# Projections, attention core and output projection of a layer joined into one program per engine

## The edit

Everything from the projections to the output projection of a layer becomes one program for each engine. Four PSUM banks (three of the scores, one of the output) are handed round the projections' results; the other four are the maxima's. The working buffers of the projections lie in buffers of the core. ScalarE writes the first bf16 part itself, beside the full-precision copy. While the second sequence is projected, the first sequence's head 0 and 1 are loaded, and from chunk 5 on three of the first 44 maxima pairs are put in at each of four places of a chunk. The loads that the scores alone need have a semaphore of their own. Output weights and the first sequence's four chunks are fetched in the last head's step, and the biases are added ahead of the products. Branches under `shares` are not taken (it is None in both layers).

```diff
+class Units:        # numbers the results t0 t1 q0 q1 (lat) k0 k1 v0 v1 of all chunks in TensorE's order
+    def bank(self, chunk, name):
+        return self.n(chunk, name) % 4
...
+def attention_layer(nc, resid, stats, ident, w, w_out, b_out, alibi, scale, tag, shares=None):
...
+        banks = ps_s + [ps_o]
...
+        EARLY = KT * QB // MW + AHEAD * QB // MW
+        FROM, STEP = CH + 1, 3
+        def early_pairs(n, place):
+            first = ((n - FROM) * 4 + place) * STEP
+            return range(min(EARLY, max(0, first)), min(EARLY, max(0, first + STEP)))
...
 SyncE
+            for n in range(CHUNKS):
+                if n == CH:
+                    for x in range(2):
+                        sp.wait_ge(stored[x], 48 * CH)
+                    load(Head(0, 0))
+                for x in range(2):
+                    store(x, n)
+                if n == CH:
+                    load(Head(0, 1))
+            for x in range(2):
+                sp.wait_ge(stored[x], 48 * CHUNKS)
+            sp.wait_ge(rows_normed, CHUNKS)
+            load(Head(0, 2))
+            place_max(Head(0, 0))
...
+                if h.n == heads - 1:      # in the loop over heads
+                    sp.wait_ge(scored, (heads - 2) * NB)
+                    for k in range(HALVES):
+                        sp.dma_start(wo[:, k, :], w_out[k * 128:(k + 1) * 128, :]).then_inc(wo_in, 16)
+                    sp.dma_start(bo, b_out.unsqueeze(0).to_broadcast([128, DIM])).then_inc(wo_in, 16)
+                    for s in range(2):
+                        sp.wait_ge(kept[s], 16 * QB * (heads // 4 + 1))
+                    for n in range(CH):
+                        fetch_chunk(n)
...
 TensorE
-            with pe.Fori(0, BATCH) as b:
+            turn(0)
+            for n in range(CHUNKS):
+                halves = [rows_t[n % 2][:, k, :] for k in range(HALVES)]
+                turned(n)
+                if n == 0:
+                    pe.wait_ge(wq_in, 16 * HALVES * (2 if latent else 1))
+                project(n, "q", wq, halves)
+                maxima(early_pairs(n, 0))
...
+                if n < CHUNKS - 1:
+                    turn(n + 1)
+                maxima(early_pairs(n, 1))
...
+                project(n, "k", wk, [lat] if latent else halves)
+                maxima(early_pairs(n, 2))
...
+                maxima(early_pairs(n, 3))
+            maxima(late_pairs())
...
+            every_head(pe, step)
+            times_v(Head(0, heads - 1), KT - 1)
+            for n in range(CHUNKS):
+                project_out(n)
...
 ScalarE
+            def copy_out_qk(x, n):
+                if n:
+                    act.wait_ge(split[x], n * 3)
+                    act.wait_ge(stored[x], n * 48)
+                for f in range(HALVES):
+                    bank, out = wait_filled(n, f"{'qk'[x]}{f}")
...
+                        nc.scalar.copy(whole[x][:, f, :], bank[:])
+                        nc.scalar.copy(part(x, 0)[:, f, :], bank[:]).then_inc(out, 1)
...
 VectorE
-                    return nc.vector.tensor_copy(parts[x][:, 0, :, :], whole[x][:])
...
+            for n in range(CHUNKS):
+                maxima(early_pairs(n, 0))
+                split_rest(0, n)
+                maxima(early_pairs(n, 1))
...
+                maxima(early_pairs(n, 2))
+                split_rest(1, n)
+                maxima(early_pairs(n, 3))
+                if n < CHUNKS - 2:
+                    norm_rows(n + 2)
+                if latent:
+                    keep_values(n)
+            maxima(late_pairs())
...
+            every_head(dve, step)
+            dve.wait_ge(wo_in, 16 * (HALVES + 1))
+            for n in range(CHUNKS):
+                add_bias(n)
+            add_out(0)
+            invert(Head(0, heads - 1))
+            for n in range(1, CHUNKS):
+                add_out(n)
```

More of the change, by code:

```diff
@@ L1094, in alibi_rows, with __init__, n, round @@
     return bits
-def attention_layer(nc, resid, stats, ident, w, w_out, b_out, alibi, scale, tag):
+class Units:
+    def __init__(self, latent):
+        self.names = ["q0", "q1"] + (["lat"] if latent else []) + ["k0", "k1", "v0", "v1"]
+        self.chunks = TILES // CHUNK
+    def n(self, chunk, name):
+        if name[0] == "t":
+            if chunk == 0:
+                return int(name[1])
+            return 2 + (chunk - 1) * (len(self.names) + 2) + (len(self.names) - 4) + int(name[1])
+        at = self.names.index(name)
+        late = at >= len(self.names) - 4 and chunk < self.chunks - 1
+        return 2 + chunk * (len(self.names) + 2) + at + (2 if late else 0)
+    def bank(self, chunk, name):
+        return self.n(chunk, name) % 4
+    def round(self, chunk, name):
+        return self.n(chunk, name) // 4 + 1
+    def all(self):
+        return 2 + self.chunks * (len(self.names) + 2) - 2
+    def rounds(self, bank):
+        return (self.all() - bank + 3) // 4
+def attention_layer(nc, resid, stats, ident, w, w_out, b_out, alibi, scale, tag, shares=None):
     shape = (3, PAIRS, HEAD_DIM, SEQ)
@@ L1102, in attention_layer @@
     attended = nc.dram_tensor(f"{tag}_attended", (PAIRS, HEAD_DIM, SEQ), F32).ap()
-    sums_d = nc.dram_tensor(f"{tag}_sums", (PAIRS, SEQ), F32).ap()
-    inv_d = nc.dram_tensor(f"{tag}_inv", (PAIRS, SEQ), F32).ap()
+    sums_d = nc.dram_tensor(f"{tag}_all_sums", (PAIRS, SEQ), F32).ap()
+    inv_d = nc.dram_tensor(f"{tag}_all_inv", (PAIRS, SEQ), F32).ap()
+    bias_rows = None if alibi is None else (alibi[0].bitcast(BF16), alibi[1].bitcast(BF16))
+    heads = PAIRS
     with ExitStack() as ctx:
-        sb, _, _ = alloc(nc, ctx, tag)
+        sb, pm, sem = alloc(nc, ctx, tag)
@@ L1107, in attention_layer @@
         values = sb("values", [128, PAIRS, SEQ // 128, HEAD_DIM], F32)
         mean, rstd = sb("mean", [128, TILES], F32), sb("rstd", [128, TILES], F32)
-        norm_stats(nc, stats, mean, rstd, tag + "n")
-        project_qkv(nc, resid, mean, rstd, ident, parts_q, parts_k, values, w, tag + "p")
-        rows = None if alibi is None else (alibi[0].bitcast(BF16), alibi[1].bitcast(BF16))
-        attention_core(nc, parts_q, parts_k, values, sums_d, inv_d, attended, rows, scale, PAIRS, tag + "c")
@@ L1113, in attention_layer @@
-        project_out(nc, resid, stats, attended, w_out, b_out, tag + "o")
+        if shares is None:
+            norm_stats(nc, stats, mean, rstd, tag + "n")
+        KT = SEQ // 128
+        QB = SEQ // 512
+        NB = QB * KT
+        AHEAD = 6
+        PROBS = 16
+        BIAS = 6 if bias_rows else 0
+        KX = 3 * HEAD_DIM
+        KX_ALL = KX + BIAS
+        KS = KX_ALL + 3 * HEAD_DIM
+        KM = KS + 3
+        LOADS_MAX = 9 + (4 if bias_rows else 0)
+        LOADS = 5
+        PLACES = 3
@@ new lines, in attention_layer @@
+        SPLITS = 5
+        MW = 2
+        NM = NB // MW
+        latent = "latent" in w
+        KD = LATENT if latent else 128
+        KN = 1 if latent else HALVES
+        CH = TILES // CHUNK // BATCH
+        CHUNKS = CH * BATCH
+        units = Units(latent)
+        q_rows = [sb(f"q_rows{s}", [128, SEQ], BF16) for s in range(4)]
+        k_rows = [sb(f"k_rows{s}", [128, SEQ], BF16) for s in range(4)]
+        low_half = [sb(f"low_half{s}", [128, SEQ + SEQ // 2], BF16) for s in range(4)]
@@ new lines, in attention_layer @@
+        v_ones = [sb(f"v_ones{s}", [128, KT, 32], F32) for s in range(4)]
+        probs = sb("probs", [128, PROBS, 512], F32)
+        out_t = [sb(f"out_t{s}", [128, 512], F32) for s in range(2)]
+        out_n = [sb(f"out_n{s}", [128, 512], F32) for s in range(2)]
+        spread = sb("spread", [128, 512], F32)
+        sums = sb("sums", [128, KT], F32)
+        inv = sb("inv", [128, KT], F32)
+        tile_max = sb("tile_max", [128, 2, KT, QB // MW], F32)
+        row_max = sb("row_max", [128, KT], F32)
@@ new lines, in attention_layer @@
+        rest = sb("rest", [128, KT], F32)
+        rest2 = sb("rest2", [128, KT], F32)
+        zero = sb("zero", [128, KT], F32)
+        max_parts = [sb(f"max_parts{s}", [128, 3, KT], BF16) for s in range(2)]
+        split_of = lambda t: t.rearrange("p (k d) -> p k d", k=HALVES)
+        rows = [probs[:, 2 * s:2 * s + 2, :].rearrange("p a (j d) -> p (a j) d", d=DIM) for s in range(2)]
+        rows_t = [probs[:, 4 + 2 * s:6 + 2 * s, :] for s in range(2)]
+        whole = [probs[:, 8 + 2 * x:10 + 2 * x, :] for x in range(2)]
@@ new lines, in attention_layer @@
+        left = [probs[:, 12 + 2 * x:14 + 2 * x, :] for x in range(2)]
+        wq = split_of(out_t[0][:])
+        wk = out_t[1][0:KD, 0:KN * DIM].rearrange("p (k d) -> p k d", k=KN)
+        wv = out_n[0][0:KD, 0:KN * DIM].rearrange("p (k d) -> p k d", k=KN)
+        if latent:
+            wl = spread[:, 0:HALVES * LATENT].rearrange("p (k d) -> p k d", k=HALVES)
+            bias_qk = spread[:, 128:128 + 2 * HALVES].rearrange("p (x f) -> p x f", x=2)
+            bias_l = spread[0:LATENT, 132:133]
+            bias_v = spread[:, 256:512]
+            lat = out_n[1][0:LATENT, :]
```

(138 more changed lines are left out.)

984 lines of the change are left out of this document (420 added, 564 removed).

## The computation

```python
def attn(x):                     # x = layernorm(h), (2, 2048, 256)
    q = (x @ Wq + bq).reshape(B, S, H, Dh)
    latent = x @ Wl + bl         # layer A; layer B projects x straight to k and v, without biases
    k = (latent @ Wk + bk).reshape(B, S, H, Dh)
    v = (latent @ Wv + bv).reshape(B, S, H, Dh)
    scores = einsum('bihd,bjhd->bhij', q, k) * SCALE      # layer B: + ALiBi
    out = einsum('bhij,bjhd->bihd', softmax(scores), v).reshape(B, S, D)
    return out @ Wo + bo
h = embed(ids)
h = h + attn_A(layernorm(h));  h = h + experts(layernorm(h))
h = h + attn_B(layernorm(h));  h = h + fp4_mlp(layernorm(h))
```

## Baseline

| | before |
|---|---|
| median of 3 runs | 4510.43 us |
| profiled execution, time / span | 4508.47 / 4506.7 us |
| TensorE busy | 4060.3 us (90%) |
| VectorE busy | 3269.1 us (73%) |
| ScalarE busy | 2668.8 us (59%) |
| mean granted TensorE clock | 0.942 of full speed |

### Its profile

The page is one execution under the profiler, slowest core; times in us unless marked ns, Lnnn a source line. Parts: engine busy times, 40 slices in busy tenths (PEclk is TensorE's granted clock), DMA queues, the critical chain, the costliest instruction groups (busy, mean ns, idle before and its releaser), DMA issues. The chain is left out here.

```text
span 4506.7 us, 89140 instructions
## 1 busy us (share of the span) xinstructions
PE 4060.3 (90%) x34580; PEld 1907.0 (42%) x34580; DVE 3269.1 (73%) x3951; ACT 2668.8 (59%) x5088; POOL 421.7 (9%) x785
## 2 busy tenths in 40 slices
PE   7589999999999966999999175999999999997798
PEld 5223333333333255888888141333333333333565
DVE  6699999999999545222222367999999999992998
ACT  3258888888888811333333021888888888884111
POOL 3000000000000001111111400000000000000000
PEclk9779999999999975999999686999999999998999
DMA  3311111111111022444444232111111111101000
GB/s 105 112 31 37 34 42 40 35 37 42 38 33 41 13 82 77 169 170 172 175 168 152 69 101 70 31 43 43 39 36 44 41 38 40 44 22 50 9 14 15
DMA packets 171768, 287.99 MB, mean 64 GB/s; under 512 B 74451, under 2 KB 127526, under 8 KB 166438
## 3 DMA queue, kind: packets, MB, share of 16 engines
q1 hardware_dynamic: 156950, 156.47, 11.6%
q0 software_dynamic: 14480, 126.79, 7.9%
HBM read 229.13 MB, written 53.22 MB: 63 GB/s over the span
## 5 line engine op out<-in xcount | busy, mean ns | idle before, releaser
L452 DVE TENSOR_REDUCE Bc_tile_max<-Bc_ps_max 128x1 f32<-128x1024 f32 x1024 | 1204.5, 1220 | 127.4 <-PE Bc_ps_max L366 100.8
L452 DVE TENSOR_REDUCE Ac_tile_max<-Ac_ps_max 128x1 f32<-128x1024 f32 x1024 | 1204.4, 1220 | 126.1 <-PE Ac_ps_max L366 99.7
L430 ACT ACTIVATE Bc_probs<-Bc_ps_s 128x512 f32<-128x512 f32 x2048 | 1110.5, 596 | 269.8 <-PE Bc_ps_s L383 247.7
L430 ACT ACTIVATE Ac_probs<-Ac_ps_s 128x512 f32<-128x512 f32 x2048 | 1110.5, 596 | 269.8 <-PE Ac_ps_s L383 247.7
L383 PE MATMUL Ac_ps_s<-Ac_q_rows,Ac_k_rows 99*32 99x512 bf16 x8192 | 628.6, 382 | 9.0 <-ACT Ac_probs L430 9.0
L383 PE MATMUL Bc_ps_s<-Bc_q_rows,Bc_k_rows 105*32 105x512 bf16 x8192 | 628.1, 382 | 9.1 <-ACT Bc_probs L430 9.1
L1545 DVE SCALAR_TENSOR_TENSOR Me_prod<-Me_ps_h,Me_wts,Me_gated 128x256 f32<-128x256 f32 (+1 forms) x273 | 132.4, 485 | 572.7 <-ACT Me_gated L1516 554.0
L394 PE MATMUL Ac_ps_o<-Ac_probs,Ac_v_ones 128*32 128x512 f32 x4096 | 533.0, 595 | 10.2 <-ACT Ac_out_t L436 7.4
L394 PE MATMUL Bc_ps_o<-Bc_probs,Bc_v_ones 128*32 128x512 f32 x4096 | 532.7, 595 | 10.2 <-ACT Bc_out_t L436 7.4
L1484 PE MATMUL Me_ps_h<-Me_rows_t,Me_wts 128*128 128x256 f32 (+1 forms) x2028 | 446.4, 380 | 7.0 <-DMA Me_wts<-in_experts,Me_which 7.0
L364 PE MATMUL Ac_ps_max<-Ac_k_rows,Ac_q_rows 48*128 48x512 bf16 x1024 | 406.0, 441 | 49.7 <-DMA Ac_low_half<-A_parts_k 27.8
(11 more groups left out here) (290 smaller groups left out, 3305.4 us busy)
## 6 DMA issues: line engine op xcount, KB each, us to landing
M_slot_out<-Me_outs SPq DMA_DIRECT2D x39, 256.0 KB
Ac_q_rows<-A_parts_q SPq DMA_DIRECT2D x128, 64.0 KB
Ac_k_rows<-A_parts_k SPq DMA_DIRECT2D x64, 128.0 KB
Ac_spread<-A_inv SPq DMA_DIRECT2D x128, 64.0 KB, 2.0
Bc_q_rows<-B_parts_q SPq DMA_DIRECT2D x128, 64.0 KB
Bc_k_rows<-B_parts_k SPq DMA_DIRECT2D x64, 128.0 KB
Bc_spread<-B_inv SPq DMA_DIRECT2D x128, 64.0 KB, 2.0
A_parts_q<-Ap_partsq SPq DMA_DIRECT2D x24, 256.0 KB, 2.4
```

Of the source, the lines that this page charges most:

```text
L430: nc.scalar.activation(probs[n % PROBS][:], ps_s[bank_turn(h, n) % 3][:], ACT.Exp, scale=scale).then_inc(exp_done, 1)
L452: nc.vector.tensor_reduce(tile_max[:, h.slot % 2, n // QB, n % QB // MW:n % QB // MW + 1], ps_max[p % 2][:].rearrange("p a n -> p (a n)"), ...
```

## Timing with the edit

Faster: a run takes 1.5% less time than it did.

The changed kernel takes 4444.32 us (median of 4 runs, 4440.19 to 4445.85) against 4509.59 us before, a ratio of 0.9853 with a 95% interval of 0.9835 to 0.987: 65 us or 1.5% less. The profiled execution has a span of 4442.8 us (before 4506.7) and a mean clock of 0.95 (before 0.942).

The account below looks back on a forecast made before the run. The core loop being untouched, gains come at its edges, with VectorE nearly setting the projections' pace: 29 us in front and 25 behind make 54 us a layer, 108 in two, for 4,402 us; predicted 4,405 us, range 4,360 to 4,450.

Parts of the forecast that it names:

- 25 us in a layer: Behind the core: last store of a head to last statistics falls from 51 us to about 26, saving 25 us.
- 29 us in each layer: In front of the core: scores start near 239 us instead of about 268 us, 29 us saved.
- Five plain chunks at 11.5 us: Projections before the core: five chunks without maxima reductions take 11.5 us each, within the 157 us to the first scores.
- The 3 us that it expected ahead of it: Start of the layer: 3 us won because only the first weights are waited for.
- Three chunks at 26 us: Last three projection chunks: 36 of 44 reductions go there, 25 us each, 26 with slower matmuls.
- some 6 us: In front of the core: stores queued behind the head loads cost some 6 us.
- 15 us for the last stores, loads and maxima: Between the last projection chunk and the first scores: 15 us for the last stores, loads and maxima.
- The second layer counted like the first: Both layers: 54 us saved in a layer, taken as 108 us in two, for 4,402 us.
- One cast of 0.69 us for each of 16 pieces: Projections: one cast of 0.69 us saved for each of 16 pieces where VectorE sets the pace.
- little of the 50 us would be hidden: First 44 maxima reductions, 50 us on VectorE: 36 go into three chunks with little room, so little is hidden.
- The rival: Cores: later loads or buffers make each of 64 heads 2 us longer, adding 128 us, about 4,530 us; slower 0.06.

## Afterwards

### Why the prediction of 4,405 us had the direction right and counted some 40 us too many

**The main cause.** The kernel became 65 us faster, and two thirds of that come from the end of each layer. The stage from the last exponential to the next part took 64.6 and 65.3 us and takes 42.6 us in both layers, 45 us saved. With the first sequence's rows fetched late again, and so no output projection beside the last head's sums, the kernel took 4464.8 us and the stages 53.3 and 53.7 us: this overlap is worth 11 us in a layer. The rest of the 22 us is, by the traces, the seam between programs with its weight loads (10.9 us from store to first matmul before, 7.3 us with the late fetch) and the bias additions done ahead (eight chunks in 26.8 instead of 34.4 us). The prediction gave this stage 25 us in a layer, 51 us down to 26 from the last head's store on; 22.0 and 22.7 were saved. From the store on it does take 26 us. What the prediction left out is that the store comes 3.3 us later after the last exponential (15.4 instead of 12.1 us), as the last head's inversion waits behind the first output sum; with the rows fetched late and the inversion first it came after 12.2 us.

**The front of a layer was the step that failed.** The prediction counted 29 us in each layer; 17.6 us were saved in A and 8.2 us in B (11.6 in a second profile of the same kernel). Its sum runs from the first transpose to the first scores: 57.5 us for five plain chunks, 84 us for three chunks of 26 with 12 reductions each and 6 us for stores behind head loads, and 15 us for the rest, 157 us. The traces give 170.0 us in A and 172.1 in B:

| | forecast | layer A | layer B |
|---|---|---|---|
| first transpose to the last split of chunk 4 | 57.5 | 65.5 | 61.8 |
| from there to the end of the 36th reduction | 84 | 84.8 | 90.9 |
| from there to the first exponential | 15 | 19.7 | 19.4 |

- *Five plain chunks at 11.5 us.* The first takes 18.3 us in A and 17.0 in B from its first transpose to its last split; the four behind it are 11.8 and 11.2 us apart. The sum put this start at nothing. The 3 us that it expected ahead of it did come: the first q is copied out at 88.5 us, before at 92.1.
- *Three chunks at 26 us, and "some 6 us" for stores queued behind head loads.* Both terms held in A: late chunks are 26.5 and 26.7 us apart, and with the head loads issued by GpSimd chunk 5 took 21.9 us instead of 28.1, the stage before the core 6.5 us less, and the kernel 4433.15 us, 8 to 11 us less. ScalarE had waited 13.39 us for one store, but only 6 of them were on the path. In B the late chunks took 28.2 and 28.0 us and chunk 5 31.2.
- *"15 us for the last stores, loads and maxima".* The transfers of the first head's maxima stood behind 14 loads for a head that is needed much later. Issued ahead of them, the stage before A's core fell by 6.9 us and the kernel to 4432.54 us, 9 to 12 us less. No row of the kernel before gave this term.
- *The second layer counted like the first.* The prediction read no row of it. Its front took 188.9 us before, 7.7 less than A's, so that much less could be saved; and TensorE was the limit of its chunks (busy 22.00 of 22 us, chunks 11.2 us apart), which may be why its late chunks cost more; no run shows that.
- *"One cast of 0.69 us for each of 16 pieces" where VectorE sets the pace.* It saved nothing: first-sequence chunks are 11.8 us apart in A, before 11.6, and 11.2 in B in both kernels, although VectorE's share fell from 20.66 of 24 us to 36.04 of 48. ScalarE now makes that part, so its copy of k takes 2.4 us instead of 1.3, and VectorE waits for it 3.0 us a chunk instead of 1.3. The forecast's own row had TensorE busier (10.66 us) than VectorE (10.38 of 12).

More than half of what the front of A gained, and nearly all of B's, is a gain that the prediction does not name, though its sum has it by counting eight chunks without a gap: the loop over sequences stood still at its turn. Before, q was copied out at 125.3 and then at 147.9 us, and the two chunks around the turn took 32.8 us in A where two others take 23.1, and 30.1 instead of 22.4 in B; unrolled, they have no such gap. That is 9.7 us in A and 7.7 in B.

**The interleaving of the first 36 reductions with the projections hides next to nothing.** The prediction said that little of the 50 us would be hidden, and that held. With all 44 pairs behind the last chunk the kernel took 4430.05 us, 11 to 14 us less, and with the head loads out of SyncE's queue the difference is 19 us (4433.15 against 4413.77 us). But most of this is the order of issue once more: with the reductions in one piece at the end, the transfers of the maxima run behind them, and from the 44th reduction to the first exponential it takes 2.7 us instead of 9 to 11, 14.7 of the 19 us in the two layers. Where both kernels were free of it, interleaved with the maxima's transfers first and not interleaved, they took 4432.54 and 4430.05 us. The interleaving by itself, up to the 44th reduction, saves 3.4 and 1.7 us in A (with and without the loads in SyncE's queue) and costs 0 to 3 and 5.6 us in B, of 41 us of reductions that it moves. A late chunk of A takes 26.5 us, 14.7 more than one without reductions, and 12 reductions one after the other are 13.6 us. Not that VectorE is full: it is busy for 80% of such a chunk in A and 70% in B. In the trace TensorE waits 3.63 us for a reduction that stands behind the split of q, and VectorE 3.57 us for scores that stand behind a projection, and the clock granted to TensorE falls from 1.00 to 0.70 in A. That the two pairs of banks and the one order of work on each engine make these waits is read from the trace; no run had more banks or another placing, and what the clock takes was not separated.

**The rival did not come.** Later loads or shared buffers could have made each of 64 heads longer. The cores took 1319.8 and 1320.4 us, before 1320.8 and 1319.8.

**Taken for unchanged.** The experts and the MLP, whose code is the same, took 3.8 and 2.3 us more, and so they did in every kernel with the common program (958.0 to 958.6 and 325.8 to 327.0 us, before 954.2 and 324.4 in the one profile of it). Of the 3.8 us, 1.8 lie in the loop of 64 steps that fills the slots of the experts with tokens: there steps start 0.54 us apart in both kernels, but with the common program from the ninth step on every eighth gap is 0.88 instead of 0.79 us and the one halfway between is 0.65 instead of 0.54, alike in two profiles. The long loop over the experts' blocks is unchanged. What makes these gaps stays open.

**How near it was.** 4444.3 us lie 6 us below the upper end of the range of 4,360 to 4,450, and nearly all that missed is on one side, so no large errors cancelled. The gain is 1.5%; if a kernel within 2% counts as the same, the outcome is the one that the prediction gave 0.03 and not the "faster" that it gave 0.91.

### What to carry to other kernels

Work put between other work to hide it needs an idle engine at the moment at which it comes, and not on average: here VectorE was idle for 20 to 30% of a late chunk, and of 41 us of reductions put there less than 4 were hidden; in the trace each of the two engines waits for the other, which is behind a piece of the other work. When such work is moved forward, look at what it used to cover: here transfers that had run behind the reductions came into the open and took back more than was won. When programs are joined, their transfers come to stand in one queue: put the small one that the next step waits for ahead of the large ones that nobody needs yet (9 to 12 us here), and read each stage of each layer by itself before counting one layer twice. The largest gain of this joint program is at its end, where finished parts are worked on while the last one's latency runs.

### What was not expected of the hardware

- Stores of 256 KB issued by SyncE while GpSimd's loads ran had landed after 10.7 us, with the DMA engines busy for 92% of this time, against a median of 2.6 us; behind the same loads in one queue it was 9.5 us.
- The load of ScalarE's table for the exponential, 1.28 us, hidden behind the first maxima before, now stands on the path of each layer: it ends at 252.0 us, where the first exponential starts. From the 44th reduction to the first exponential it was 1.3 us before, and 2.7 us at best in the joint programs. The Trainium skill, ScalarE: Activation LUTs, "What ACT_TABLE_LOAD costs", gives about 1283 ns for the load itself, and this trace agrees.
- TensorE's granted clock was 1.00 through the plain chunks and 0.70 to 0.80 (between its levels of 1.2 and 2.4 GHz) in chunks where it stood still for 3 to 4 us between groups of matmuls.
